# Attention in a staged kernel: scores and mask one step later, turns of q and k sooner, and part of the output norm on GpSimd

## What was changed

The scores of a chunk and their mask are made in the step after that of its front, at the head of TensorE's order and right behind the rotation on VectorE. TensorE turns the value slots and q and k before it adds the sums, and the output projection stands behind the outputs. ScalarE copies the turned parts ahead of the turned output. GpSimd does the variance add and the product with the inverse root; the factor of the mean goes into ScalarE's square. VectorE's running sums of the value slots wait for ScalarE's copy of them, and no longer the other way round.

```diff
--- before.py
+++ after.py
234.76 0.44 PE L1568 MATMUL bank<-cst,prob 128*128 128x128 f32 x2
...
237.62 0.76 DVE L1194 SCALAR_TENSOR_TENSOR o<-o,o_rstd 128x128 f32<-128x128 f32 x1
...
239.61 0.44 PE L1606 MATMUL bank<-wo,o_t 128*128 128x128 f32 x2
...
240.59 0.26 DVE L1201 TENSOR_TENSOR x<-bank,x 128x128 f32 x1
...
240.78 0.40 DVE L1135 TENSOR_REDUCE logit_min<-logit 128x4 f32<-128x256 f32 x1
...
241.15 0.39 PE L1509 MATMUL bank<-qk_t 96*128 96x128 f16 x4
...
241.54 1.06 ACT L497 ACTIVATE prob<-logit,logit_min 128x64 f32<-128x64 f32 x4
...
242.83 0.43 PE L1568 MATMUL bank<-cst,prob 128*128 128x128 f32 x2 -191,6 +191,7 234.76 0.44 PE L1568 MATMUL bank<-cst,prob 128*128 128x128 f32 x2
...
237.62 0.76 DVE L1194 SCALAR_TENSOR_TENSOR o<-o,o_rstd 128x128 f32<-128x128 f32 x1
...
239.61 0.44 PE L1606 MATMUL bank<-wo,o_t 128*128 128x128 f32 x2
...
240.59 0.26 DVE L1201 TENSOR_TENSOR x<-bank,x 128x128 f32 x1
...
240.78 0.40 DVE L1135 TENSOR_REDUCE logit_min<-logit 128x4 f32<-128x256 f32 x1
...
241.15 0.39 PE L1509 MATMUL bank<-qk_t 96*128 96x128 f16 x4
...
241.54 1.06 ACT L497 ACTIVATE prob<-logit,logit_min 128x64 f32<-128x64 f32 x4
...
242.83 0.43 PE L1568 MATMUL bank<-cst,prob 128*128 128x128 f32 x2
 
         var_e = sb("var_e", [P, NC])
         power = sb("power", [P, NC])
+        eps = sb("eps", [P, H])
         o2 = sb("o2", [P, D])
         o3 = sb("o3", [P, D])
         o_t = sb("o_t", [P, P])
234.76 0.44 PE L1568 MATMUL bank<-cst,prob 128*128 128x128 f32 x2
...
237.62 0.76 DVE L1194 SCALAR_TENSOR_TENSOR o<-o,o_rstd 128x128 f32<-128x128 f32 x1
...
239.61 0.44 PE L1606 MATMUL bank<-wo,o_t 128*128 128x128 f32 x2
...
240.59 0.26 DVE L1201 TENSOR_TENSOR x<-bank,x 128x128 f32 x1
...
240.78 0.40 DVE L1135 TENSOR_REDUCE logit_min<-logit 128x4 f32<-128x256 f32 x1
...
241.15 0.39 PE L1509 MATMUL bank<-qk_t 96*128 96x128 f16 x4
...
241.54 1.06 ACT L497 ACTIVATE prob<-logit,logit_min 128x64 f32<-128x64 f32 x4
...
242.83 0.43 PE L1568 MATMUL bank<-cst,prob 128*128 128x128 f32 x2 -470,7 +471,6 234.76 0.44 PE L1568 MATMUL bank<-cst,prob 128*128 128x128 f32 x2
...
237.62 0.76 DVE L1194 SCALAR_TENSOR_TENSOR o<-o,o_rstd 128x128 f32<-128x128 f32 x1
...
239.61 0.44 PE L1606 MATMUL bank<-wo,o_t 128*128 128x128 f32 x2
...
240.59 0.26 DVE L1201 TENSOR_TENSOR x<-bank,x 128x128 f32 x1
...
240.78 0.40 DVE L1135 TENSOR_REDUCE logit_min<-logit 128x4 f32<-128x256 f32 x1
...
241.15 0.39 PE L1509 MATMUL bank<-qk_t 96*128 96x128 f16 x4
...
241.54 1.06 ACT L497 ACTIVATE prob<-logit,logit_min 128x64 f32<-128x64 f32 x4
...
242.83 0.43 PE L1568 MATMUL bank<-cst,prob 128*128 128x128 f32 x2
             def copy_value_slots(c, p, n):
 
                 act.wait_ge(S["vslot_turned"], c + 1)
-                act.wait_ge(S["v_summed"], c + 1)
                 if n >= 2:
                     act.wait_ge(S["a_done"], c - 1)
                 for j in range(2):
234.76 0.44 PE L1568 MATMUL bank<-cst,prob 128*128 128x128 f32 x2
...
237.62 0.76 DVE L1194 SCALAR_TENSOR_TENSOR o<-o,o_rstd 128x128 f32<-128x128 f32 x1
...
239.61 0.44 PE L1606 MATMUL bank<-wo,o_t 128*128 128x128 f32 x2
...
240.59 0.26 DVE L1201 TENSOR_TENSOR x<-bank,x 128x128 f32 x1
...
240.78 0.40 DVE L1135 TENSOR_REDUCE logit_min<-logit 128x4 f32<-128x256 f32 x1
...
241.15 0.39 PE L1509 MATMUL bank<-qk_t 96*128 96x128 f16 x4
...
241.54 1.06 ACT L497 ACTIVATE prob<-logit,logit_min 128x64 f32<-128x64 f32 x4
...
242.83 0.43 PE L1568 MATMUL bank<-cst,prob 128*128 128x128 f32 x2 -502,7 +502,7 234.76 0.44 PE L1568 MATMUL bank<-cst,prob 128*128 128x128 f32 x2
...
237.62 0.76 DVE L1194 SCALAR_TENSOR_TENSOR o<-o,o_rstd 128x128 f32<-128x128 f32 x1
...
239.61 0.44 PE L1606 MATMUL bank<-wo,o_t 128*128 128x128 f32 x2
...
240.59 0.26 DVE L1201 TENSOR_TENSOR x<-bank,x 128x128 f32 x1
...
240.78 0.40 DVE L1135 TENSOR_REDUCE logit_min<-logit 128x4 f32<-128x256 f32 x1
...
241.15 0.39 PE L1509 MATMUL bank<-qk_t 96*128 96x128 f16 x4
...
241.54 1.06 ACT L497 ACTIVATE prob<-logit,logit_min 128x64 f32<-128x64 f32 x4
...
242.83 0.43 PE L1568 MATMUL bank<-cst,prob 128*128 128x128 f32 x2
                 act.wait_ge(S["o1_done"], c + 1)
                 if n >= 1:
                     act.wait_ge(S["ss_done"], c)
-                act.activation(o_sq[:, :], o1[:, :], ACT.Square).then_inc(S["sq_done"], 1)
+                act.activation(o_sq[:, :], o1[:, :], ACT.Square, scale=DK ** -0.5).then_inc(S["sq_done"], 1)
 
             def copy_o(c, p, n):
 
234.76 0.44 PE L1568 MATMUL bank<-cst,prob 128*128 128x128 f32 x2
...
237.62 0.76 DVE L1194 SCALAR_TENSOR_TENSOR o<-o,o_rstd 128x128 f32<-128x128 f32 x1
...
239.61 0.44 PE L1606 MATMUL bank<-wo,o_t 128*128 128x128 f32 x2
...
240.59 0.26 DVE L1201 TENSOR_TENSOR x<-bank,x 128x128 f32 x1
...
240.78 0.40 DVE L1135 TENSOR_REDUCE logit_min<-logit 128x4 f32<-128x256 f32 x1
...
241.15 0.39 PE L1509 MATMUL bank<-qk_t 96*128 96x128 f16 x4
...
241.54 1.06 ACT L497 ACTIVATE prob<-logit,logit_min 128x64 f32<-128x64 f32 x4
...
242.83 0.43 PE L1568 MATMUL bank<-cst,prob 128*128 128x128 f32 x2 -527,12 +527,12 234.76 0.44 PE L1568 MATMUL bank<-cst,prob 128*128 128x128 f32 x2
...
237.62 0.76 DVE L1194 SCALAR_TENSOR_TENSOR o<-o,o_rstd 128x128 f32<-128x128 f32 x1
...
239.61 0.44 PE L1606 MATMUL bank<-wo,o_t 128*128 128x128 f32 x2
...
240.59 0.26 DVE L1201 TENSOR_TENSOR x<-bank,x 128x128 f32 x1
...
240.78 0.40 DVE L1135 TENSOR_REDUCE logit_min<-logit 128x4 f32<-128x256 f32 x1
...
241.15 0.39 PE L1509 MATMUL bank<-qk_t 96*128 96x128 f16 x4
...
241.54 1.06 ACT L497 ACTIVATE prob<-logit,logit_min 128x64 f32<-128x64 f32 x4
...
242.83 0.43 PE L1568 MATMUL bank<-cst,prob 128*128 128x128 f32 x2
                     act.preload_act_table(ACT.Silu)
                     gate_silu(3)
                     act.preload_act_table_set("natural_log_exp_and_others")
+                if front:
+                    copy_value_slots(*front)
+                if front:
+                    copy_qk_parts(*front)
                 if end:
                     copy_o(*end)
-                if front:
-                    copy_qk_parts(*front)
-                if front:
-                    copy_value_slots(*front)
                 if mid:
                     soft_exp(*mid)
                 if last:
234.76 0.44 PE L1568 MATMUL bank<-cst,prob 128*128 128x128 f32 x2
...
237.62 0.76 DVE L1194 SCALAR_TENSOR_TENSOR o<-o,o_rstd 128x128 f32<-128x128 f32 x1
...
239.61 0.44 PE L1606 MATMUL bank<-wo,o_t 128*128 128x128 f32 x2
...
240.59 0.26 DVE L1201 TENSOR_TENSOR x<-bank,x 128x128 f32 x1
...
240.78 0.40 DVE L1135 TENSOR_REDUCE logit_min<-logit 128x4 f32<-128x256 f32 x1
...
241.15 0.39 PE L1509 MATMUL bank<-qk_t 96*128 96x128 f16 x4
...
241.54 1.06 ACT L497 ACTIVATE prob<-logit,logit_min 128x64 f32<-128x64 f32 x4
...
242.83 0.43 PE L1568 MATMUL bank<-cst,prob 128*128 128x128 f32 x2 -633,10 +633,23 234.76 0.44 PE L1568 MATMUL bank<-cst,prob 128*128 128x128 f32 x2
...
237.62 0.76 DVE L1194 SCALAR_TENSOR_TENSOR o<-o,o_rstd 128x128 f32<-128x128 f32 x1
...
239.61 0.44 PE L1606 MATMUL bank<-wo,o_t 128*128 128x128 f32 x2
...
240.59 0.26 DVE L1201 TENSOR_TENSOR x<-bank,x 128x128 f32 x1
...
240.78 0.40 DVE L1135 TENSOR_REDUCE logit_min<-logit 128x4 f32<-128x256 f32 x1
...
241.15 0.39 PE L1509 MATMUL bank<-qk_t 96*128 96x128 f16 x4
...
241.54 1.06 ACT L497 ACTIVATE prob<-logit,logit_min 128x64 f32<-128x64 f32 x4
...
242.83 0.43 PE L1568 MATMUL bank<-cst,prob 128*128 128x128 f32 x2
 
             def root_o(c, p, n):
 
+                pool.wait_ge(S["ss_done"], c + 1)
+                if n >= 1:
+                    pool.wait_ge(S["orstd_done"], c)
+                nc.gpsimd.tensor_tensor(o_var[:, :], o_ss[:, :], eps[:, :], ALU.add).then_inc(S["o_var_done"], 1)
                 pool.wait_ge(S["o_var_done"], c + 1)
                 if n >= 1:
                     pool.wait_ge(S["o3_done"], c)
                 nc.gpsimd.tensor_tensor(o_rstd[:, :], o_var[:, :], power[:, 0:H], ALU.pow).then_inc(S["orstd_done"], 1)
+
+            def apply_o(c, p, n):
+
+                pool.wait_ge(S["orstd_done"], c + 1)
+                pool.wait_ge(S["o2_done"], c + 1)
+                if n >= 1:
+                    pool.wait_ge(S["o_turned"], c)
+                nc.gpsimd.tensor_tensor(o3[:, :].rearrange("p (h d) -> p h d", h=H), o2[:, :].rearrange("p (h d) -> p h d", h=H),
+                                        o_rstd[:, :].unsqueeze(2).broadcast_to([P, H, DK]), ALU.mult).then_inc(S["o3_done"], 1)
 
             def scale_low(scaled):
 
234.76 0.44 PE L1568 MATMUL bank<-cst,prob 128*128 128x128 f32 x2
...
237.62 0.76 DVE L1194 SCALAR_TENSOR_TENSOR o<-o,o_rstd 128x128 f32<-128x128 f32 x1
...
239.61 0.44 PE L1606 MATMUL bank<-wo,o_t 128*128 128x128 f32 x2
...
240.59 0.26 DVE L1201 TENSOR_TENSOR x<-bank,x 128x128 f32 x1
...
240.78 0.40 DVE L1135 TENSOR_REDUCE logit_min<-logit 128x4 f32<-128x256 f32 x1
...
241.15 0.39 PE L1509 MATMUL bank<-qk_t 96*128 96x128 f16 x4
...
241.54 1.06 ACT L497 ACTIVATE prob<-logit,logit_min 128x64 f32<-128x64 f32 x4
...
```

(61 more changed lines are left out.)

## What the kernel has to compute

```python
q = rope(x @ Wq); k = rope(x @ Wk); v = x @ Wv
wk = exp(clip(x @ sk_w1 @ sk_w2 + sk_b2)); zk = cumsum(wk over tokens)
wv = exp(clip(x @ sv_w1 @ sv_w2 + sv_b2)); zv = cumsum(wv over tokens)
S = where(causal, q @ k.T, 0)
p = softmax(S @ wk * Dk ** -0.5 / zk)
A = where(causal, (p / zv) @ wv.T, 0)
o = A @ v
on = o * rsqrt(mean(o * o over a head) + EPS) * gnorm_w
y = (on * silu(x @ Wg)) @ Wo
```

## Baseline

| | us |
|---|---|
| median of 3 runs | 485.95 (485.03 to 486.31) |
| profiled execution: its own time | 487.85 |
| profiled execution: span | 486.0 |
| busy in the span: TensorE / VectorE / ScalarE / GpSimd | 452.6 / 347.1 / 305.1 / 282.5 |
| busy from 225.0 to 238.5 (13.5 us of the attention loop): TensorE / VectorE / ScalarE / GpSimd | 12.83 / 12.71 / 11.09 / 8.23 |

### One profiled run, no edit

The page is one execution under the profiler, slowest core; times in us unless marked ns, Lnnn a source line. Parts: engine busy times, 40 slices in busy tenths (PEclk is TensorE's granted clock), DMA queues, the critical chain, the costliest instruction groups (busy, mean ns, idle before and its releaser), DMA issues. The chain is left out here.

```text
span 486.0 us, 11973 instructions
## 1 busy us (share of the span) xinstructions
PE 452.6 (93%) x3914; PEld 319.0 (66%) x3914; DVE 347.1 (71%) x1014; ACT 305.1 (63%) x634; POOL 282.5 (58%) x345
## 2 busy tenths in 40 slices
PE   6989999999999958999999999896989999999996
PEld 2555666666666736888888888663656666666664
DVE  4669787775676645999999999745576666666664
ACT  3775766557667638777878787625646555555553
POOL 8746899865676633445454545344355666555663
PEclk9899999999999979999999999956999999999999
DMA  8111210000000000000000000000000000000002
GB/s 260 47 34 33 66 34 1 1 2 1 2 1 1 3 1 0 2 2 2 0 0 0 0 0 0 0 0 1 2 2 1 0 0 0 0 0 0 0 0 86
DMA packets 6852, 7.13 MB, mean 15 GB/s; under 512 B 834, under 2 KB 5314, under 8 KB 6820
## 3 DMA queue, kind: packets, MB, share of 16 engines
q1 hardware_dynamic: 6676, 6.33, 4.4%
q10 hardware_dynamic: 144, 0.39, 0.2%
HBM read 5.67 MB, written 1.05 MB: 14 GB/s over the span
## 5 line engine op out<-in xcount | busy, mean ns | idle before, releaser
L618 POOL TENSOR_TENSOR h_lo<-h,h_hi 128x512 f16<-128x512 f32 x144 | 168.9, 1175 | 107.0 <-ACT h_hi L343 106.5
L973 DVE SCALAR_TENSOR_TENSOR h<-bank,gate_s 128x512 f32<-128x512 f32 x144 | 99.2, 689 | 91.0 <-ACT gate_s L334 44.2
L334 ACT ACTIVATE gate_s<-bank 128x512 f32<-128x512 f32 x144 | 85.6, 595 | 92.9 <-PE bank L1379 91.8
L1373 PE MATMUL bank<-xt_hi,w_hi 128*128 128x512 f16 x288 | 112.1, 389 | 9.5 <-DVE h L973 5.1
L1376 PE MATMUL bank<-xt_hi,w_lo 128*128 128x512 f16 x288 | 112.2, 390 | 0.0
L1379 PE MATMUL bank<-xt_lo,w_hi 128*128 128x512 f16 x288 | 112.1, 389 | 0.0
L1359 PE MATMUL bank<-w_hi,h_hi 128*128 128x128 f16 (+1 forms) x576 | 104.3, 220 | 1.1 <-POOL h_lo L618 0.8
L1359 PE MATMUL bank<-w_lo,h_hi 128*128 128x128 f16 (+1 forms) x576 | 104.3, 220 | 0.0
L1359 PE MATMUL bank<-w_hi,h_lo 128*128 128x128 f16 (+1 forms) x576 | 104.2, 220 | 0.0
L343 ACT ACTIVATE h_hi<-h 128x512 f16<-128x512 f32 x144 | 89.8, 623 | 17.9 <-DVE h L973 17.0
L961 DVE SCALAR_TENSOR_TENSOR x<-bank,wts,x 128x128 f32<-128x128 f32 x288 | 87.3, 345 | 3.5 <-PE bank L1359 2.5
(11 more groups left out here) (168 smaller groups left out, 796.4 us busy)
## 6 DMA issues: line engine op xcount, KB each, us to landing
wf<-in_w_ffn SPq DMA_DIRECT2D x8, 384.0 KB, 3.3
x<-in_x SPq DMA_DIRECT2D x4, 256.0 KB, 4.6
out_dram<-x SPq DMA_DIRECT2D x4, 256.0 KB, 2.3
cst<-in_consts SPq DMA_DIRECT2D x1, 391.0 KB, 6.1
wf<-in_w_ffn ACTq DMA_DIRECT2D x1, 384.0 KB, 4.0
wqkvg<-in_w_qkvg SPq DMA_DIRECT2D x1, 256.0 KB
wslots<-in_w_slots SPq DMA_DIRECT2D x3, 64.0 KB
cst<-in_consts SPq DMA_DIRECT2D x1, 64.0 KB, 4.1
```

The lines of the kernel that those rows point to most:

```text
L334: act.activation(gate_s[:, ih, :], gate_ps[ih][:, :], ACT.Silu, scale=1.0 / (XS * WS)).then_inc(silu_done, 1)
L618: nc.gpsimd.tensor_tensor(h_lo[:, slot, ih, :], h32[:, (IH * slot + ih) % RING, :], h_hi[:, slot, ih, :], ALU.subtract).then_inc(hlo_done, 1)
L973: nc.vector.scalar_tensor_tensor(h32[:, (IH * slot + ih) % RING, :], up_ps[ih][:, :], HS / (XS * WS), gate_s[:, ih, :], ALU.mult, ALU.mult ...
L1373: mm(ps[:, :], wcols(w_hi, e, at, P), xt_hi[:, ts], start=True, stop=False)
```

## Expected

The series from late output projection through add_y to turn_p was to bound the attention step: 8.4 us against 8.07, 0.33 more in 14 steps, about 5 us, with the first two perhaps gaining half a microsecond each; 490 us, range 483.5 to 496.5.

## Measured

Slower: a run takes 1.1% more time than it did.

| | before | after |
|---|---|---|
| median, us | 486.13 (485.03 to 487.39, 4 runs) | 491.81 (490.48 to 492.36, 4 runs) |
| ratio of after to before | | 1.0111, 95% interval 1.0093 to 1.0128 |
| span of the profiled execution, us | 486.0 | 490.6 |
| a step of the attention loop, mean of ten, us | 8.03 | 8.63 |
| turn of the probabilities of the second and of the last chunk, at us | 202.45 to 314.23 | 201.60 to 323.19 |

The kernel is 1.1% slower. One execution of a kernel of the experiments (666.9 us, the norm's part back on VectorE) ran at a granted clock of 0.65 throughout and is left out. The next lines are of the page of the kernel after: span, busy time by engine, the granted clock in 40 slices, and two groups (line, engine, operation, count, busy and mean, idle time before it and what ended most of it).

What follows compares the result with a forecast made beforehand.

Steps and rivals of the forecast that it cites:

- Main cause: Attention steps: late out_proj, add_y, soft_min, exponent and turn_p run in series; 8.4 us a step against 8.07; slower 0.70.
- The step's size: Attention step, turn_p to next turn_p: 8.4 us against 8.07, 0.33 us more in each of 14 steps.
- the hand-overs: Links of the attention step's series: projection's result 0.44 us, then 0.04 to add_y; about 0.1 us of hand-overs at the end.
- the single step that it took as base: Attention step before the change, from turn of the probabilities at 234.76 to the next at 242.83: 8.07 us.
- The other links: Rest of the attention step's series: 0.19 us until soft_min starts, 0.40 for it, 1.06 for the four exponents.
- The last step: End of the attention: counted among the 14 steps with an end part, each 0.33 us longer.
- The gain at the start: First two attention steps, which have no add_y: may gain half a microsecond each.
- The way to the other side: Attention steps: the series is covered and TensorE's own work sets the step; kernel 479 us; faster by over 0.3%: 0.20.
- Less work on VectorE: Attention step: 0.76 us product and small variance add leave VectorE; about 0.8 us less if its row alone set the step.

## Review

### Why the prediction was right, and where its terms were off

**Main cause, forecast and shown.** VectorE adds the projected output to x (add_y) ahead of the row minimum of the next softmax (soft_min). The prediction said that moving the output projection behind the outputs, with this order left as it is, puts projection, add_y, soft_min, the exponents and TensorE's turn of the probabilities in series, and that each step gets longer, however much work leaves VectorE. That is what happened: 491.81 us against 486.13, with VectorE idle 1.08 us before add_y and TensorE idle 0.8 to 0.9 us before the turn in the loop steps. Three kernels tie it down. With the late projection alone in the kernel before, the time was 494.9 us. In the changed kernel, with add_y alone moved two places back, behind the division of the outputs by the sums of the probabilities, it was 484.8 us. In the kernel before, the same move of add_y gave 487.0 against 486.2 us, no difference.

**The step's size was too small.** The prediction put the step at 8.4 us against 8.07, 0.33 more. Measured were 8.63 against 8.03, 0.60 more. The term that was mis-sized is the hand-overs: the prediction reckoned 0.48 us from the projection's start to add_y, and 0.61 passed (the projection's result took 0.47 us, and 0.14 passed until add_y); every second step has a further 0.16 us between the exponents and the turn (1.28 for 1.12), and the single step that it took as base was 0.04 us above the mean. The other links held: 6.17 us from the turn to the projection (6.19 reckoned), 0.21 to soft_min (0.19), and 0.44 from there to the exponents (0.40 reckoned).

**The last step was counted like the others.** The prediction gave it the same 0.33 us; in the profiled execution it lost 2.29, 9.59 us instead of 7.30. Without a following chunk to work on this step had been short, and the series keeps it long: with the norm's part back on VectorE, which has the same series, it took 8.41 us at a granted clock of 1.00, 1.1 more than before the change. The other 1.2 us are the clock, which was 0.82 in this step of the changed kernel; a fall of the clock was in no term of the prediction. So the attention lost 9.8 us from the second turn of the probabilities to the last, twice the 5 us of the prediction.

**What came back was not in the sum.** From the last turn of the probabilities to the second router the changed kernel needs 26.2 us, the kernel before 30.9, and the granted clock is 0.80 there against 0.62. The prediction counted nothing behind the attention. With this the two misses cancel for the most part: that 490 us stood so close to 491.8 is luck, while the direction and the mechanism are not. TensorE was busy for 20.05 us of this stretch instead of 25.46, with nearly the same number of instructions, and its idle time grew from 5.4 to 6.2 us, so the gain is the higher clock. The same stretch took 26.3 us with add_y moved and 26.3 with the norm's part back on VectorE, so neither of these is its source; in the kernel before with the late projection alone it took 28.8. Which part of the new order keeps the clock up, no run separates.

**The gain at the start held.** Half a microsecond for each of the first two steps, which have no add_y, was forecast, and the turn of the second chunk came 0.85 us earlier.

**The way to the other side was priced too fast.** It was said that, with the series covered, TensorE's own work would set the step and the kernel take 479 us. With add_y out of the series it took 484.8: the step was then 8.25 us, longer than the 8.03 before the change. Steps of 7.81 us alternate with steps of 8.72, and in the longer ones TensorE waits 0.73 us for GpSimd's low parts of q and k (qk_low), which stand behind the norm's inverse root. The prediction named that order and counted nothing for it; in the changed kernel itself that was right, as the series hid it. With qk_low ahead of the inverse root the time was 485.9 us, and the wait had moved to the norm's product, up to 0.56 us. What alone would bring the step down is not shown.

**Less work on VectorE bought little.** The 0.9 us of instructions taken off VectorE did not shorten the step, as the engine then waited for the projection. Back on VectorE they made the step 8.71 us instead of 8.63 and the time 494.3 us. They stand ahead of the mask of the weights, which had ended 0.29 us before the outputs began and now ended 0.09 us before, while VectorE's idle time stands behind it. That the 0.08 us come from this is a reading of the rows, and most of the 2.5 us stays open. The Trainium skill, "Perfetto Trace Analysis", section Optimization Strategy, advises to find the gaps on the engine in question and the semaphore that each waits on; the trace agrees, as the gap ahead of the turn of the probabilities led back by add_y to the projection, and the one move there was worth 7.0 us.

### What to carry to other kernels

An engine that runs in a fixed order hands every wait of one instruction to all that stand behind it. When a producer moves to the end of a step, look on the consumer's engine for what stands behind the consumer and doesn't need it: here one small addition held the softmax back, and putting it two places later paid 7.0 us (491.8 to 484.8). Idle time takes up moved work only where it stands behind the same waits as that work; and the last step of a pipeline, which has no next one to work on, should be priced by itself. A difference in the granted clock of one stretch (here 4.7 us behind the attention, and 1.2 us the other way in its last step) should be taken out before a time is put down to an order.

### What the runs showed of the hardware

VectorE's last part of the inverse of the sums (128x512, two inputs in the on-chip memory, SBUF) took 679 ns in the kernel before. In the changed one it overlaps GpSimd's low parts of q and k (qk_low, at 230.20 for 0.72 us, this one at 230.43), and the group of it from 210 to 300 us on VectorE reads:

```profile
L1137 DVE SCALAR_TENSOR_TENSOR slot_inv<-slot_zi,slot_i 128x512 f32<-128x512 f32 x11 | 11.5, 1044 | 0.4
```

With qk_low moved ahead of the power that makes the norm's inverse root, in the kernel with add_y moved too, VectorE's instruction took 692 ns again, and the power beside it grew from 1017 ns to this (GpSimd, the same stretch):

```profile
L643 POOL TENSOR_TENSOR o_rstd<-o_var,power 128x4 f32<-128x4 f32 x11 | 16.1, 1464 | 0.9
```

So one of the two engines was held up by some 0.36 to 0.45 us in each step, now this one and now that, and in the changed kernel GpSimd's product behind it as well (844 ns on average, 0.40 us where nothing overlaps it). With add_y alone moved, the start decides from step to step: at 229.88 us VectorE's instruction begins 0.07 us ahead of qk_low, and it takes 0.69 us and qk_low 1.15; at 238.20 qk_low begins 0.01 us ahead, and there qk_low takes 0.67 us and VectorE's instruction 1.21. The first kind are the steps in which TensorE waits 0.73 us for qk_low. By the rule of the Trainium skill, "SBUF — State Buffer", section Who interferes with whom, a VectorE instruction with both inputs in SBUF and a GpSimd instruction that reads it contend for one pair of ports, and the later one is blocked until the first is done. The trace agrees: VectorE's instruction at 230.43 is the later of the two and ends at 231.47, 0.55 us after qk_low, and the one at 238.21 also ends 0.55 us after qk_low, though it began earlier against it. In the changed kernel this was hidden, as the mask behind it ended 0.29 us before the outputs began.
